# Transposing the rounded inner activations by one DMA per tile instead of eight TensorE transposes, with the down products placed later

## The chip, the cores and the metric

The kernel runs on one core of a Trainium2 chip. The metric is the device time of one execution in microseconds. Before the change it is 463.06 us, the median of 3 runs (461.25 to 463.54). One execution was recorded by the hardware profiler; everything called "the trace" below is that execution.

## The reference, cut to what matters

The model is a gated recurrence followed by a quantised feed-forward layer, both with a residual. The recurrence runs over 256 time steps for 16 sequences of width 256:

```python
x = x + xattn(layernorm(x), ctx, ctx)          # below
x = x + ffn(layernorm(x))

def step(carry, xs):                           # 256 of these, one after the other
    r, state = carry
    r = decay * r + kt * vt
    inp = (qt * r) @ Wi.T + bi
    gate = sigmoid(inp @ Wg.T + bg)
    blended = gate * state + (1.0 - gate) * inp
    state = tanh(blended @ A.T + inp @ Bm.T)
    return (r, state), state @ Wo.T + bo

def act_quant(x):
    scale = 127.0 / clip(max(abs(x), axis=-1), 1e-5)
    return clip(round(x * scale), -128, 127) / scale

def ffn(x):                                    # weights are quantised to -1, 0, 1 times a scale
    g = silu(act_quant(x) @ wq(w_gate).T)      # 256 -> 1024
    u = act_quant(x) @ wq(w_up).T
    h = g * u
    return act_quant(h) @ wq(w_down).T         # 1024 -> 256
```

The change concerns only the last line: how `h`, rounded to whole numbers, gets from "one row per position" to "one column per position", the form in which the down product needs it.

## The kernel before, in words

**Tiles and phases.** The 16 x 256 positions are cut into 32 tiles of 8 time steps x 16 sequences, 128 positions each. A tile passes through a software pipeline over several phases; phase `off` (from -3 to 34) works on several tiles at once. Tile `off` ("now") goes through its 8 recurrence steps. Tile `off+1` ("front") gets its input and gate products. Tiles `off+2` and `off+3` are normalised, and their part of `r` is scanned. Tile `off-1` ("back") gets its output product, second norm, quantisation and gate and up products. Tile `off-2` ("h") finishes `h`, its maximum, its rounding (`h_round`) and its transpose. Tile `off-3` ("last") gets its down product and is stored.

**Steps.** Each phase is cut into 8 steps, s = 0 to 7. Every engine's program is written out by hand as a loop over phases and steps, so the order in which an engine works is exactly the order of the code; nothing reorders it. Engines wait for each other through counting semaphores (`after(engine, semaphore, tile)`), and a waiting instruction holds all that is behind it on its engine.

**One recurrence step.** ScalarE writes the 16 new states (`state`, L393, tanh). VectorE multiplies them by the gate and rounds to fp16 (`kept_hi`, L515). GpSimd computes the same product in f32 (`kept`, L250) and the rounding remainder (`kept_lo`, L254); at s = 3 VectorE does this instead. TensorE adds 12 products with `kept_hi` and 8 with `kept_lo` into the bank `z` (L726), and the next tanh reads it. The other work is placed between these: on TensorE, "the slot of step s" is what stands behind the 20 products of step s and ahead of those of step s+1.

**The feed-forward tail.** At s = 4 ScalarE writes `h_round` = h x scale + a magic number (L432), whose low 16 bits are an fp16 number. At s = 6 TensorE transposes these fp16 halves in eight 128 x 128 pieces into the PSUM bank `front` (L848). At s = 7 ScalarE takes the magic number off and writes the transposed `hq_t` in bf16 (L454). In the next phase TensorE does the eight down products (`down_part`, L739 to L748). `DOWN_BLOCKS` (L67) says in the slot of which step each of the eight blocks stands: block 0 at s = 1, block 1 at s = 2, blocks 2 to 7 at s = 4. VectorE scales and adds the result to `x_out` at s = 6 (L690).

**The DMA queue of SyncE (SP).** Per phase SP issues, in this order: `x_in` and `ctx_in` of tile `off+3`, `x_res` of tile `off`, and the store of tile `off-3`, which waits for `x_out` at s = 6. `ctx_in` is read by ScalarE at s = 2 (`scan_in`, L416).

## Time and profile before

| | |
|---|---|
| time, median of 3 runs | 463.06 us (461.25 to 463.54) |
| time of the profiled execution | 463.07 us |
| its span, first to last instruction | 461.1 us |
| TensorE: matmul / weight load busy | 416.4 us (90%) / 366.4 us (79%) |
| VectorE busy | 383.7 us (83%) |
| ScalarE busy | 232.0 us (50%) |
| GpSimd busy | 227.0 us (49%) |
| mean granted TensorE clock | 0.961 of full speed |

Busy time is the sum of an engine's instruction durations. Matmuls overlap each other and their ends are modelled, so a TensorE at 90% is not necessarily full. A timeline row gives the start in us, the duration in us, the engine, the line of the kernel, the operation, what it writes and reads with their shapes, and how many neighbouring instructions are merged in it; in square brackets, if the engine was idle ahead of it, for how long and what ended the wait. PE is TensorE's matmul side, PEld its weight loads, DVE VectorE, ACT ScalarE, POOL GpSimd, SPq the DMA-issuing side of SyncE.

### The profile page before, as it was taken

How to read it: one execution, taken by the hardware profiler on the slowest of the kernel's cores; microseconds unless marked ns; L12 is line 12 of the kernel's file. 1: busy time of each engine (PE TensorE's matmuls, PEld its weight loads, DVE VectorE, ACT ScalarE, POOL GpSimd, SP SyncE). 2: the span in 40 equal slices, each digit the busy share in tenths (PEclk: the TensorE clock that was granted, in tenths of full speed). 3: DMA queues.
4: the chain of work that ended last, by engine and by line, in shares of the span. 5: the costliest groups of instructions: out<-in, count | busy, mean ns of one | idle time of the engine just before them, and what ended most of it. 6: DMA issues, size and time to landing. Idle time of an engine off the chain costs nothing. (4 is left out here: it accounts for less than half of the span.)

```text
span 461.1 us, 18664 instructions
## 1 busy us (share of the span) xinstructions
PE 416.4 (90%) x7174; PEld 366.4 (79%) x7174; DVE 383.7 (83%) x1408; ACT 232.0 (50%) x628; POOL 227.0 (49%) x650
## 2 busy tenths in 40 slices
PE   1889999999999999999999999999999999999852
PEld 1778778888898888888888888888888888898531
DVE  4665988988998888898898888888898888887663
ACT  2555555555555455555455455555455455555432
POOL 2234555555545555555555555555545555544410
PEclk9956999999999999999999999999999999999787
DMA  7801101110111111111011111111011111000000
GB/s 216 321 2 37 36 4 47 48 49 15 36 47 49 48 49 47 48 50 32 26 41 49 49 48 48 47 41 49 22 37 48 49 47 50 24 26 26 14 11 23
DMA packets 20248, 22.56 MB, mean 49 GB/s; under 512 B 2624, under 2 KB 19136, under 8 KB 19776
## 3 DMA queue, kind: packets, MB, share of 16 engines
q1 hardware_dynamic: 19584, 20.33, 14.1%
q8 instruction: 56, 0.92, 0.8%
q10 hardware_dynamic: 576, 1.05, 0.7%
q14 instruction: 32, 0.26, 0.2%
HBM read 17.17 MB, written 4.19 MB: 46 GB/s over the span
## 5 line engine op out<-in xcount | busy, mean ns | idle before, releaser
L393 ACT ACTIVATE state<-z_bank 128x32 f32<-128x32 f32 x256 | 50.6, 198 | 191.4 <-PE z_bank L726 187.4
L726 PEld LDWEIGHTS z_bank<-kept_hi,a_part 128*128 128x128 bf16 x3072 | 110.4, 96 | 25.3 <-DVE kept_hi L515 13.5
L726 PE MATMUL z_bank<-kept_hi,a_part 128*128 128x16 f16 x3072 | 115.5, 170 | 4.9 <-DVE kept_hi L515 4.8
L250 POOL TENSOR_TENSOR kept<-state,scaled_gate 128x32 f32<-128x32 f32 x224 | 58.8, 263 | 110.7 <-ACT state L393 110.2
L726 PE MATMUL z_bank<-kept_lo,a_part 128*128 128x16 f16 x2048 | 89.9, 170 | 16.0 <-POOL kept_lo L254 15.9
L254 POOL TENSOR_TENSOR kept_lo<-kept,kept_hi 128x32 f16<-128x32 f32 x224 | 75.2, 336 | 43.2 <-DVE kept_hi L515 33.2
L726 PEld LDWEIGHTS z_bank<-kept_lo,a_part 128*128 128x128 bf16 x2048 | 69.4, 96 | 19.8 <-POOL kept_lo L254 18.9
L528 DVE SCALAR_TENSOR_TENSOR h<-g_bank,gu_step,sig 128x256 f32<-128x256 f32 (+1 forms) x96 | 54.5, 568 | 15.7 <-ACT sig L379 15.7
L515 DVE TENSOR_TENSOR kept_hi<-state,scaled_gate 128x32 f16<-128x32 f32 x256 | 48.0, 187 | 22.8 <-ACT state L393 21.7
L538 DVE TENSOR_TENSOR h<-h,u_bank 128x256 f32<-128x256 f32 x128 | 53.2, 417 | 11.6 <-PE u_bank L731 11.3
L379 ACT ACTIVATE sig<-g_bank,gu_step 128x512 f32<-128x512 f32 x64 | 44.0, 688 | 10.5 <-PE g_bank L731 10.5
L547 DVE TENSOR_REDUCE h_max<-h 128x1 f32<-128x256 f32 (+1 forms) x96 | 48.4, 504 | 0.4 <-issue 0.3
L745 PE MATMUL down_bank<-w_q,hq_t 128*128 128x256 bf16 x256 | 43.4, 276 | 1.1 <-ACT hq_t L454 1.1
L731 PE MATMUL u_bank<-w_q,yq_t 128*128 128x512 bf16 x128 | 44.1, 389 | 0.0
L318 POOL TENSOR_TENSOR var<-mv,eps 128x1 f32<-128x1 f32 x64 | 13.6, 213 | 56.9 <-DVE mv L587 44.1
L432 ACT ACTIVATE h_round<-h,h_scale 128x1024 f32<-128x1024 f32 x32 | 36.6, 1143 | 9.7 <-DVE h_scale L624 9.6
L731 PE MATMUL g_bank<-w_q,yq_t 128*128 128x512 bf16 x128 | 39.6, 392 | 0.9 <-ACT yq_t L439 0.9
L710 PE MATMUL front<-inp,wg_sb 128*128 128x128 f32 x256 | 38.7, 297 | 0.9 <-ACT inp L409 0.9
L320 POOL TENSOR_TENSOR rstd<-var,minus_half 128x1 f32<-128x1 f32 x64 | 36.8, 575 | 5.0
L710 PE MATMUL front<-ret,wi_sb 128*128 128x128 f32 x256 | 38.0, 294 | 1.2 <-DVE ret L664 1.0
L717 PE MATMUL z_bank<-inp,bm_sb 128*128 128x128 f32 x256 | 38.1, 294 | 0.0
L717 PE MATMUL z_bank<-cand,a_sb 128*128 128x128 f32 x256 | 37.2, 291 | 0.0
(79 smaller groups left out, 750.5 us busy)
## 6 DMA issues: line engine op xcount, KB each, us to landing
x_in<-x SPq DMA_DIRECT2D x32, 128.0 KB, 2.2
ctx_in<-ctx_t SPq DMA_DIRECT2D x32, 128.0 KB, 2.3
x_res<-x SPq DMA_DIRECT2D x32, 128.0 KB, 2.3
out<-x_out SPq DMA_DIRECT2D x32, 128.0 KB, 1.7
w_f<-w_gate SPq DMA_DIRECT2D x1, 1024.0 KB, 5.1
w_f<-w_up SPq DMA_DIRECT2D x1, 1024.0 KB, 7.1
w_f<-w_down SPq DMA_DIRECT2D x1, 1024.0 KB, 9.1
wg_sb<-wg ACTq DMA_DIRECT2D x1, 256.0 KB, 3.3
```

The costliest lines, as they stand in the source:

```text
L250: ops.tensor_tensor(kept[:, :, :], state_before(eng, tile, s), scaled_gate[tile[1] % 2][:, :, s, :], ALU.mult).then_inc(kept_done[s], 1)
L254: ops.tensor_tensor(kept_lo[:, :, :], kept[:, :, :], kept_hi[:, :, :], ALU.subtract).then_inc(lo_done[s], 1)
L379: nc.scalar.activation(sig[:, n * HALF:(n + 1) * HALF], g_bank[n][:, :], ACT.Sigmoid, scale=step[:, 0:1]).then_inc(sig_done[n], 1)
L393: nc.scalar.activation(state[b][:, :, s, :], z[b][:, :, s, :], ACT.Tanh).then_inc(state_done[s], 1)
L515: nc.vector.tensor_tensor(kept_hi[:, :, :], state_before(dve, tile, s), scaled_gate[tile[1] % 2][:, :, s, :], ALU.mult).then_inc(hi_done[s ...
L528: nc.vector.scalar_tensor_tensor(h[:, at:to], g_bank[half][:, at - half * HALF:to - half * HALF], step[:, 0:1], sig[:, at:to], ALU.mult, A ...
L538: nc.vector.tensor_tensor(part, part, u_bank[n][:, at:at + QUARTER], ALU.mult).then_inc(up_done[q], 1)
L547: nc.vector.tensor_reduce(h_max[:, n:n + 1], h[:, at:to], AX.X, ALU.max, apply_absolute_value=True).then_inc(h_max_done[n], 1)
L710: last = nc.tensor.matmul(out_ps[:, n, :], weights[:, k, n * P:(n + 1) * P], moving[:, k, :], start=(k == 0), stop=(k == KB - 1))
L717: last = nc.tensor.matmul(z_bank[b][:, n * P:(n + 1) * P], weights[:, k, n * P:(n + 1) * P], moving[:, k, :], start=(start and k == 0), st ...
L726: last = nc.tensor.matmul(z[tile[1] % 2][:, n, s, :], a_part[part][:, k, n * P:(n + 1) * P], kept_part[:, k, :], start=False, stop=True, s ...
L731: return nc.tensor.matmul(ps[:, :], yq_t[:, k, :], weights[:, k, n * HALF:(n + 1) * HALF], start=(k == 0), stop=(k == KB - 1))
```

## The change

The transpose of the rounded `h` is done by a DMA. ScalarE at s = 7 now takes the magic number off `h_round` in SBUF and writes `hq`, bf16, not transposed. SP then issues one DMA transpose of the whole 128 x 1024 tile from `hq` to `hq_t`, behind the store of its phase and ahead of the next phase's loads. The eight TensorE transposes at s = 6 are gone. TensorE waits for the DMA ahead of block 0 of the down products. The blocks now stand in the slots of s = 2 (0, 1), s = 3 (2, 3) and s = 4 (4 to 7). In the diff `after_turn` is the wait for the DMA, and `turned_tile` is tile `off-2`.

```diff
--- before.py
+++ after.py
@@ -64,7 +64,7 @@
 
 
 MAGIC_16 = MAGIC + F16_BITS
-DOWN_BLOCKS = ((), (0,), (1,), (), (2, 3, 4, 5, 6, 7))
+DOWN_BLOCKS = ((), (), (0, 1), (2, 3), (4, 5, 6, 7))
 KEPT_ON_VECTOR = 3
 UNROLLED = 4
 
@@ -150,6 +150,7 @@
         h_top, h_clip, h_inv, h_scale = (sb(n, [P, 1]) for n in ("h_top", "h_clip", "h_inv", "h_scale"))
         d_step = pair("d_step", [P, 1])
         h_round = sb("h_round", [P, INNER])
+        hq = sb("hq", [P, INNER], BF16)
         hq_t = sb("hq_t", [P, JB, P], BF16)
         x_out = pair("x_out", [P, DIM])
 
@@ -161,7 +162,6 @@
         xn_t = front[:, 0:DIM].rearrange("p (k t b) -> p k t b", k=KB, b=BATCH)
         inp_ps = front[:, DIM:2 * DIM].rearrange("p (k n) -> p k n", k=KB)
         gate_ps = front[:, 0:DIM].rearrange("p (k n) -> p k n", k=KB)
-        h_t = front[:, :].bitcast(F16).rearrange("p (j n) -> p j n", j=JB)
         wo_ps = [zb[:, DIM:2 * DIM] for zb in z_bank]
         y_t = g_bank[0][:, :].bitcast(F16)[:, 0:DIM].rearrange("p (k n) -> p k n", k=KB)
         down_ps = down_bank[:, 0:DIM]
@@ -206,8 +206,8 @@
         up_done = sems("up_done", 4)
         h_top_done, h_clip_done, h_inv_done, h_scale_done, d_step_done, h_round_done = (
             sem(n) for n in ("h_top_done", "h_clip_done", "h_inv_done", "h_scale_done", "d_step_done", "h_round_done"))
-        h_t_done, hq_t_done, down_done, x2_copied, out_done = (
-            sem(n) for n in ("h_t_done", "hq_t_done", "down_done", "x2_copied", "out_done"))
+        hq_done, hq_t_done, down_done, x2_copied, out_done = (
+            sem(n) for n in ("hq_done", "hq_t_done", "down_done", "x2_copied", "out_done"))
 
         def active(tile):
             base, off = tile
@@ -231,6 +231,12 @@
             if not isinstance(count, int) or count > 0:
                 eng.wait_ge(pair_of_sems[off % 2], count)
 
+        def after_turn(eng, tile, back_by=0):
+
+            base, off = tile
+            if base + off - back_by >= 0:
+                eng.wait_ge(hq_t_done, 16 * (base + off - back_by + 1))
+
         def phases(eng, phase):
 
             for p in range(FIRST_PHASE, END_PHASE):
@@ -268,7 +274,7 @@
                              ctx_t[base + off, :, :]).then_inc(ctx_loaded[b], 16)
 
             def phase(base, off):
-                early, now, stored_tile = (base, off + 3), (base, off), (base, off - 3)
+                early, now, turned_tile, stored_tile = (base, off + 3), (base, off), (base, off - 2), (base, off - 3)
                 if active(early):
                     load_front(early)
                 if isinstance(base, int) and off == FIRST_PHASE:
@@ -291,6 +297,11 @@
                     after(sp, out_done, stored_tile)
                     sp.dma_start(out[base + (off - 3), :, :], x_out[(off - 3) % 2][:, :]).then_inc(
                         stored[(off - 3) % 2], 16)
+                if active(turned_tile):
+
+                    after(sp, hq_done, turned_tile)
+                    after(sp, down_done, turned_tile, 1)
+                    sp.dma_start_transpose(hq_t[:, :, :], hq[:, :]).then_inc(hq_t_done, 16)
             phases(sp, phase)
 
             for b in range(2):
@@ -428,8 +439,8 @@
 
                         after(act, h_scale_done, h_tile)
 
-                        after(act, h_t_done, h_tile, 1)
-                        nc.scalar.activation(h_round[:, :], h[:, :], ACT.Copy, bias=MAGIC_16,
+                        after(act, hq_done, h_tile, 1)
+                        nc.scalar.activation(h_round[:, :], h[:, :], ACT.Copy, bias=MAGIC,
                                              scale=h_scale[:, 0:1]).then_inc(h_round_done, 1)
                     if s == 5 and active(back_tile):
 
@@ -448,10 +459,10 @@
                         sigmoid(back_tile, 0, gu_step[1 - b])
                     if s == 7 and active(h_tile):
 
-                        after(act, h_t_done, h_tile)
-
-                        after(act, down_done, h_tile, 1)
-                        nc.scalar.activation(hq_t[:, :, :], h_t, ACT.Copy, bias=-F16_MAGIC).then_inc(hq_t_done, 1)
+                        after(act, h_round_done, h_tile)
+
+                        after_turn(act, h_tile, 1)
+                        nc.scalar.activation(hq[:, :], h_round[:, :], ACT.Copy, bias=-MAGIC).then_inc(hq_done, 1)
             phases(act, phase)
 
         @block.vector
@@ -739,7 +750,7 @@
             def down_part(tile, blocks):
                 for j in blocks:
                     if j == 0:
-                        after(pe, hq_t_done, tile)
+                        after_turn(pe, tile)
 
                         after(pe, out_done, tile, 1)
                     last = nc.tensor.matmul(down_ps, hq_t[:, j, :], wdown_q[:, j, :], start=(j == 0),
@@ -765,8 +776,6 @@
                         if static and off == -1:
                             pe.wait_ge(attn_w[0], 16)
                         after(pe, ret_done, front_tile)
-
-                        after(pe, hq_t_done, last_tile)
                         product(inp_ps, wi_sb, ret[:, :, :, :].rearrange("p k t b -> p k (t b)"), wi_done)
                     if static and (off, s) in TOTAL_AT:
 
@@ -839,15 +848,6 @@
 
                         after(pe, yq_t_done, back_tile)
                         inner_product(back_tile, wgate_q, g_bank[0], 0, g_done[0])
-                    if s == 6 and active(h_tile):
-                        after(pe, h_round_done, h_tile)
-
-                        after(pe, ret_done, next_tile)
-                        after(pe, gate_done, front_tile)
-                        for j in range(JB):
-                            last = nc.tensor.transpose(h_t[:, j, :], low_half(h_round)[:, j * P:(j + 1) * P],
-                                                       ident_f16[:, :])
-                        last.then_inc(h_t_done, 1)
                     if s == 7 and active(back_tile):
                         after(pe, up_done[1], back_tile, 1)
                         inner_product(back_tile, wup_q, u_bank[0], 0, u_done[0])
```

TensorE, one steady phase of before, from the slot of s = 1 to the slot of s = 4 (L726 are the recurrence products, L745 the down products, L793 the output product, L717 the Bm product, L819 the transposes of `xn`):

```order
157 L793 MATMUL z_bank<-wo_sb,state 128x256 x2
158 L745 MATMUL down_bank<-w_q,hq_t 128x256
159 L726 MATMUL z_bank<-kept_hi,a_part 128x16 x12
160 L726 MATMUL z_bank<-kept_lo,a_part 128x16 x8
161 L710 MATMUL front<-inp,wg_sb 128x128 x4
162 L745 MATMUL down_bank<-w_q,hq_t 128x256
163 L726 MATMUL z_bank<-kept_hi,a_part 128x16 x12
164 L726 MATMUL z_bank<-kept_lo,a_part 128x16 x8
165 L717 MATMUL z_bank<-inp,bm_sb 128x128 x4
166 L726 MATMUL z_bank<-kept_hi,a_part 128x16 x12
167 L726 MATMUL z_bank<-kept_lo,a_part 128x16 x8
168 L745 MATMUL down_bank<-w_q,hq_t 128x256 x6
```

The same stretch of the changed kernel (its L756 are the down products, L737 the recurrence products):

```order
154 L802 MATMUL z_bank<-wo_sb,state 128x256 x2
155 L737 MATMUL z_bank<-kept_hi,a_part 128x16 x12
156 L737 MATMUL z_bank<-kept_lo,a_part 128x16 x8
157 L721 MATMUL front<-inp,wg_sb 128x128 x4
158 L756 MATMUL down_bank<-w_q,hq_t 128x256 x2
159 L737 MATMUL z_bank<-kept_hi,a_part 128x16 x12
160 L737 MATMUL z_bank<-kept_lo,a_part 128x16 x8
161 L728 MATMUL z_bank<-inp,bm_sb 128x128 x4
162 L756 MATMUL down_bank<-w_q,hq_t 128x256 x2
163 L737 MATMUL z_bank<-kept_hi,a_part 128x16 x12
164 L737 MATMUL z_bank<-kept_lo,a_part 128x16 x8
165 L756 MATMUL down_bank<-w_q,hq_t 128x256 x4
```

Counted in blocks, the recurrence products of step 2 have one block fewer ahead of them, those of step 3 as many as before, those of step 4 two more, and those of step 5 as many as before.

SyncE's DMA queue, one phase of the changed kernel; without the row of the transpose it is the order of before:

```order
57 L294 DMA x_res1<-x 128x256
58 L298 DMA out<-x_out0 128x256
59 L304 DMA_TRANSPOSE hq_t<-hq 128x8x128
60 L271 DMA x_in1<-x 128x256
61 L273 DMA ctx_in1<-ctx_t 128x256
62 L294 DMA x_res0<-x 128x256
```

The loads of the next phase's tiles now stand behind the transpose, which itself waits for `hq`, written at s = 7.

## Rows read from the trace of the kernel before

**Rows 1.** The page: busy us by engine; the down products (busy, mean ns of one, idle).

```profile
PE 416.4 (90%) x7174; PEld 366.4 (79%) x7174; DVE 383.7 (83%) x1408; ACT 232.0 (50%) x628; POOL 227.0 (49%) x650
...
L745 PE MATMUL down_bank<-w_q,hq_t 128*128 128x256 bf16 x256 | 43.4, 276 | 1.1 <-ACT hq_t L454 1.1
```

**Rows 2.** Busy time over one phase: length, engines, granted clock, DMA share.

```profile
236.50:249.36 12.86, 12.36 (x226) 11.07 (x226) 11.52 (x43) 6.78 (x19) 6.97 (x21) 1.00 0.14 43
```

**Rows 3.** The waits: who waited for whom, total us, times, longest.

```profile
ACT state L393 <- PE z_bank L726: 187.4, 227, 2.1
```

**Rows 4.** Timeline of a steady phase, slot of s = 2 to step 6.

```profile
249.29 0.10 PEld L745 LDWEIGHTS down_bank<-w_q,hq_t 128*128 128x128 bf16 x1
...
251.49 0.81 PE L745 MATMUL down_bank<-w_q,hq_t 128*128 128x256 bf16 x6
251.67 0.20 ACT L393 ACTIVATE state<-z_bank 128x32 f32<-128x32 f32 x1 [0.76 <-PE z_bank L726]
...
251.91 0.19 DVE L515 TENSOR_TENSOR kept_hi<-state,scaled_gate 128x32 f16<-128x32 f32 x1
...
252.26 0.46 PEld L726 LDWEIGHTS z_bank<-kept_hi,a_part 128*128 128x128 bf16 x12
252.29 0.31 POOL L254 TENSOR_TENSOR kept_lo<-kept,kept_hi 128x32 f16<-128x32 f32 x1
...
252.65 0.27 PEld L726 LDWEIGHTS z_bank<-kept_lo,a_part 128*128 128x128 bf16 x8
...
253.66 0.20 DVE L515 TENSOR_TENSOR kept_hi<-state,scaled_gate 128x32 f16<-128x32 f32 x1
```

**Rows 5.** Timeline, step 7 to step 0 of the phase before that.

```profile
243.58 0.48 DVE L528 SCALAR_TENSOR_TENSOR h<-g_bank,gu_step,sig 128x256 f32<-128x256 f32 x1 [0.39 <-ACT sig L379]
...
243.79 0.20 ACT L393 ACTIVATE state<-z_bank 128x32 f32<-128x32 f32 x1 [0.24 <-PE z_bank L726]
...
243.88 1.02 ACT L454 ACTIVATE hq_t<-front 128x1024 bf16<-128x1024 f16 x1
...
244.09 0.19 DVE L515 TENSOR_TENSOR kept_hi<-state,scaled_gate 128x32 f16<-128x32 f32 x1
```

**Rows 6.** Timeline, step 6 to step 7, around the eight transposes.

```profile
255.30 0.65 PEld L848 LDWEIGHTS front<-ident_f,h_round 128*128 128x128 f16 x8
...
255.90 0.25 POOL L254 TENSOR_TENSOR kept_lo<-kept,kept_hi 128x32 f16<-128x32 f32 x1
255.91 0.41 PEld L726 LDWEIGHTS z_bank<-kept_hi,a_part 128*128 128x128 bf16 x12
...
256.25 0.27 PEld L726 LDWEIGHTS z_bank<-kept_lo,a_part 128*128 128x128 bf16 x8
```

**Rows 7.** The DMA issues: KB each, median us from issue to landing.

```profile
ctx_in<-ctx_t SPq DMA_DIRECT2D x32, 128.0 KB, 2.3
...
out<-x_out SPq DMA_DIRECT2D x32, 128.0 KB, 1.7
...
w_f<-w_down SPq DMA_DIRECT2D x1, 1024.0 KB, 9.1
wg_sb<-wg ACTq DMA_DIRECT2D x1, 256.0 KB, 3.3
...
wo_sb<-wo ACTq DMA_DIRECT2D x1, 256.0 KB, 5.9
```

**Rows 8.** Timeline: the reader of `ctx_in`, and an issue of it.

```profile
248.70 0.41 ACT L416 ACTIVATE scan_in<-ctx_in 128x256 f32<-128x256 f32 x1
...
250.19 0.20 ACT L393 ACTIVATE state<-z_bank 128x32 f32<-128x32 f32 x1 [1.09 <-PE z_bank L726]
...
256.05 0.45 SPq L267 DMA_DIRECT2D ctx_in<-ctx_t  x1
```

**Rows 9.** Timeline of the end: rounding and down products of the last tile.

```profile
453.58 1.15 ACT L432 ACTIVATE h_round<-h,h_scale 128x1024 f32<-128x1024 f32 x1 [3.79 <-DVE h_scale L624]
...
456.52 1.89 PE L745 MATMUL down_bank<-w_q,hq_t 128*128 128x256 bf16 x8 [1.12 <-ACT hq_t L454]
```

## The prediction

> **What bounds the kernel now.** I read the page first, for the engines: TensorE 90% busy, VectorE 83%, ScalarE and GpSimd half idle [rows 1]. Then one steady phase: all of those I looked at are 12.86 us long, with TensorE's matmuls busy for 12.36 us of it, VectorE for 11.52 us, the granted clock at 1.00 and the DMA engines at 0.14 [rows 2]. 32 tiles x 12.86 us is 411 us of the span's 461, so what a phase gains or loses counts about 30 times. Third, the waits: the longest by far is the tanh waiting for the recurrence products, 187.4 us in 227 waits [rows 3]. That says only that the recurrence goes through TensorE, not what makes TensorE late. For that I read the timeline of one phase step by step, asking at each step what released the recurrence products. The reader is to see three regimes.
>
> From the slot of s = 0 to step 5 TensorE runs without a gap: the products of a step start when the work of the slot ahead of them is through. At step 5 a second limit lies right beside it. The tanh of step 4 ends at 251.67 + 0.20 = 251.87; `kept_hi` starts at 251.91; GpSimd's `kept_lo` ends at 252.29 + 0.31 = 252.60, and the loads of its products start at 252.65, with no reserve [rows 4]. VectorE is then packed until the `kept_hi` of step 6 at 253.66 [rows 4].
>
> At step 7 the eight transposes hold TensorE: their loads run from 255.30 for 0.65 us, and those of the recurrence follow at 255.91. But GpSimd's `kept_lo` ends at 255.90 + 0.25 = 256.15 and its products load at 256.25 [rows 6]: at most 0.1 us behind TensorE comes GpSimd.
>
> At step 0 the releaser is VectorE: `kept_hi` starts at 244.09, when the silu product ends (243.58 + 0.48 = 244.06), and that one had waited for ScalarE's sigmoid, not for the transposes [rows 5]. The tanh of step 7 ended at 243.99.
>
> **The change part by part.** The sum is made against the profiled execution, 463.07 us (span 461.1 us by the table, and 2.0 around it), which is the median of the runs, 463.06.
>
> The transposes removed. They take 0.65 us of TensorE per phase [rows 6]. Without them the products of step 7 with `kept_hi` start earlier, but those with `kept_lo` can start at most 256.25 - 256.15 = 0.1 us earlier, less the time of a signal: where `kept_lo` was already limiting it took 252.65 - 252.60 = 0.05 us [rows 4], so 0.05 us are to be had. Then the next `kept_hi` waits for VectorE's silu product, which does not move [rows 5]. I take 0 for this part, with 0.05 x 30 phases = 1.5 us of gain as its best end while these two rows limit, and the full 0.65 us x 30 = 19.5 us if they did not (a rival).
>
> The down blocks moved. Six blocks take 0.81 us of which the last one's run is 0.276, so one block costs (0.81 - 0.276) / 5 = 0.107 us in the stream [rows 1, 4]. The products of step 4 have two more blocks ahead of them, so the tanh of step 4 comes 0.214 us later. TensorE is as far as before again ahead of step 5, but the chain is not: tanh, `kept`, `kept_lo` had no reserve at step 5, and VectorE has none up to the `kept_hi` of step 6. So 0.214 us is not given back. The block taken from ahead of step 2 gives nothing: TensorE has the same work ahead of step 3 as before. 29 phases hold both a recurrence and down products: 29 x 0.214 = +6.2 us. Bounds: 0 if a later slot absorbs it, 29 x 0.25 = 7.3 if the block ahead of step 2 brings a small loss of its own.
>
> ScalarE. The new `hq` reads f32 from SBUF and writes SBUF, as `h_round` does in 1.15 us for the same shape [rows 9], where the PSUM form took 1.02 us [rows 5]. From 243.88 it ends at 245.03, ahead of the tanh of step 0. Nothing in a phase; if that cover were gone, 0.13 x 30 = 4 us.
>
> The transpose and its wait. No row of before shows a DMA transpose. The wait stands on TensorE ahead of block 0, and the whole recurrence is queued behind it. `hq` is there at 245.03. The second block's weights load at 249.29 [rows 4]; one block fewer ahead, block 0 is now due at 249.18. So the DMA may take 249.18 - 245.03 = 4.15 us from the end of `hq` to the signal, and each us more costs 29 us. From both sides: a 128 KB store lands in 1.7 us; a 1 MB load took 9.1 us; a 128 KB load takes 2.3 us; the 256 KB loads, the same bytes as `hq`, took 3.3 to 5.9 us, the longer ones while other weights were moving [rows 7]. In the steady phase the DMA engines are 0.14 busy [rows 2], so the nearest row is 3.3 us, and I take that: hidden, with 0.85 us to spare. The ends 1.7 and 9.1 stay for the range: 0 and (9.1 - 4.15) x 29 = 144 us.
>
> The Trainium skill, "Advanced Engine Details and Errata", section X-Bar Transpose (TRN2), says that transpose DMAs on this chip are as fast as regular ones; by that the 3.3 us would hold, and the sum with it. "VectorE: DVE Perf Modes", section The three transpose paths, speaks against the change: it gives 1309 ns for one 128 x 128 bf16 block by DMA and 390 ns on TensorE. Here eight TensorE transposes together take 0.65 us of the stream [rows 6], far less than eight times 390 ns; if the DMA went at eight times its figure, the estimate would be 10.5 us, 6.3 us late in each phase, and a time of about 660 us. No run so far shows which holds.
>
> SP's queue. The next `x_in` and `ctx_in` now wait for `hq`. At 0.45 us an issue [rows 8], the transpose, `x_in`, then `ctx_in` go out from 245.03 on, `ctx_in` at about 246.0, landing at 248.3. ScalarE reads it at 248.70 [rows 8]. If it is late, the tanh of step 3 (250.19) suffers once `scan_in` (0.41 us) starts after 249.78 [rows 8]. Hidden, with 1.5 us of reserve.
>
> The end. For the last tile nothing hides the chain. Before, from the end of `h_round` (454.73) to the down products (456.52) it is 1.79 us [rows 9]; after, `hq` 1.15 + DMA 3.3 = 4.45. That is +2.7 us (1.1 to 8.5 by the two ends).
>
> Sum: 463.07 + 0 + 6.2 + 2.7 = 472.0 us.
>
> **The rivals.**
> Transpose late: TensorE stands ahead of block 0 in every phase. For it: 5.9 us was seen for the same bytes [rows 7], and a transpose scatters what a copy moves in rows. Against it: that was a load at the start, when the other weights were moving too. At 5.9 us: 1.75 x 29 = 51, and 2.6 more at the end: 525 us. At 9.1 us: 144 and 5.8: 621 us.
>
> Loads late: the transpose is in time, but `ctx_in` goes through the same DMA engines and only starts when the transpose is through: 245.03 + 3.3 + 2.3 = 250.63, 0.85 us after 249.78. 29 x 0.85 = 25: 497 us. Against it: 2.3 us is from issue, most of which could pass beside the transpose.
>
> Faster, because TensorE is the bound: matmuls busy for 12.36 of 12.86 us [rows 2] say that 0.65 us less work makes the phase shorter. It needs VectorE and GpSimd to follow, and they hold steps 6, 7 and 0 by at most 0.1 us of reserve [rows 5, 6]. In full: 463.1 - 19.5 + 2.7 = 446 us. It decides from a gain of 0.17 us per phase on (5 us to cover the end and the bound), about a quarter of the transposes.
>
> No change: the two blocks more ahead of step 4 are absorbed, and 0.05 us is gained at step 7: 463.1 - 1.5 + 2.7 = 464.3 us. Against it: the rows of step 5.
>
> **How the numbers follow.** Within 0.5%, 2.3 us, this kernel's runs can't tell a change from none. Hidden and slower by the blocks and the end (472): 0.42, its own range 467 to 480. Transpose late, 4.15 to 6.6 us (up to 545): 0.20; later than that: 0.12. Loads late: 0.06. No change: 0.09. Faster: 0.11. So faster 0.11, same 0.09, slower 0.80. The range 460 to 545 leaves out some 0.07 below (most of the faster case) and 0.12 above.
>
> **What would show it.** In the trace after: the DMA transpose's row with its time to landing, 3.3 us; no wait of the down products for it except at the end; a phase of 13.08 us in place of 12.86, with the growth between the tanh of step 3 and that of step 5, and nothing gained between steps 6 and 0; `hq` at 1.15 us; `scan_in` not waiting for `ctx_in`; some 2.7 us more from the last `h_round` to the last down products. I am wrong if TensorE waits for the DMA in each phase (then the DMA's time is the term that I mis-sized), or if the phase is shorter than 12.8 us (then the two limits that I read beside TensorE weren't fixed).

## The result, and the profile after

The changed kernel takes 469.45 us, the median of 4 runs (467.15 to 470.83), beside 463.15 us (461.25 to 463.54) for the kernel before in the same session. The ratio is 1.014 with a 95% interval of 1.0114 to 1.0166: slower by 6.3 us. The forecast was 472.0 us, in a range from 460 to 545. The profiled execution of the changed kernel is the slowest of its four (470.83 us), so a sum over its phases comes out some 1.4 us above the median.

| | before | after |
|---|---|---|
| time, median | 463.15 us | 469.45 us |
| span of the profiled execution | 461.1 us | 468.9 us |
| TensorE matmul / weight load busy | 416.4 / 366.4 us | 411.4 / 347.7 us |
| mean granted TensorE clock | 0.961 | 0.960 |
| bytes moved by the DMA engines | 22.56 MB | 30.92 MB |

The page of the changed kernel, the busy times and the DMA part, answers to [rows 1, 7]:

```profile
PE 411.4 (88%) x6857; PEld 347.7 (74%) x6918; DVE 383.1 (82%) x1408; ACT 234.3 (50%) x628; POOL 225.6 (48%) x650
...
DMA packets 54038, 30.92 MB, mean 66 GB/s; under 512 B 36416, under 2 KB 52928, under 8 KB 53568
...
x_in<-x SPq DMA_DIRECT2D x32, 128.0 KB, 2.7
ctx_in<-ctx_t SPq DMA_DIRECT2D x32, 128.0 KB, 2.5
...
hq_t<-hq SPq DMA_TRANSPOSE x32, 3.1
```

TensorE's weight loads fell by 18.7 us and the kernel still became slower. The last row is the transpose: 3.1 us from issue to landing, where I had taken 3.3.

The waits of the changed kernel (who waited for whom, total us, times, longest) tell where the transpose is felt:

```profile
ACT scan_in L427 <- DMA ctx_in<-ctx_t: 35.6, 28, 4.6
...
PEld down_bank L756 <- DMA hq_t<-hq: 12.6, 6, 6.4
```

TensorE waited for the transpose six times: in three of the 29 full phases, by 0.6 to 0.7 us each, and three times in the draining ones, the last for 6.4 us at the very end. ScalarE waited for `ctx_in` 28 times. Before, `ctx_in` was late only at the start.

To see what a phase lost, I took the start of every tanh from the timelines and the distance from one to the next, median over phases 5 to 28 (step 2 means from the tanh of step 2 to that of step 3). The experiments, explained in the next section, are measured in the same way:

| us | 0 | 1 | 2 | 3 | 4 | 5 | 6 | 7 | phase, median | phase, mean |
|---|---|---|---|---|---|---|---|---|---|---|
| before | 1.68 | 1.69 | 1.59 | 1.48 | 1.38 | 2.22 | 1.38 | 1.44 | 12.86 | 12.91 |
| after | 1.64 | 1.60 | 1.70 | 1.69 | 1.37 | 2.21 | 1.33 | 1.44 | 12.98 | 13.16 |
| blocks_only | 1.69 | 1.60 | 1.70 | 1.70 | 1.37 | 2.21 | 1.38 | 1.44 | 13.08 | 13.11 |
| no_turn_old_blocks | 1.64 | 1.69 | 1.59 | 1.48 | 1.38 | 2.21 | 1.32 | 1.44 | 12.75 | 12.79 |
| no_turn_new_blocks | 1.64 | 1.60 | 1.70 | 1.70 | 1.37 | 2.21 | 1.32 | 1.44 | 12.98 | 13.00 |
| turn_unread | 1.64 | 1.60 | 1.80 | 1.60 | 1.38 | 2.21 | 1.33 | 1.44 | 12.99 | 13.13 |
| loads_first | 1.64 | 1.60 | 1.70 | 1.70 | 1.37 | 2.21 | 1.33 | 1.44 | 12.99 | 13.09 |
| blocks_balanced | 1.64 | 1.60 | 1.70 | 1.48 | 1.38 | 2.21 | 1.33 | 1.44 | 12.81 | 12.99 |
| loads_first_balanced | 1.64 | 1.60 | 1.70 | 1.48 | 1.38 | 2.21 | 1.33 | 1.44 | 12.78 | 12.90 |
| loads_first_later | 1.64 | 1.60 | 1.52 | 1.70 | 1.38 | 2.21 | 1.32 | 1.44 | 12.80 | 12.84 |
| turn_twice | 1.64 | 1.60 | 3.60 | 1.29 | 1.47 | 2.21 | 1.33 | 1.44 | 14.57 | 14.60 |
| turn_halves | 1.64 | 1.60 | 3.03 | 1.29 | 1.47 | 2.21 | 1.33 | 1.44 | 14.02 | 14.07 |

Three things stand in the second row. Steps 2 and 3 grew by 0.11 and 0.21 us, and step 1 shrank by 0.09: the moved blocks. Steps 6 and 0 shrank by 0.05 and 0.04: a gain that I had put at zero. And the mean lies 0.18 us above the median, where before it lay 0.05 above: in 9 of the 29 full phases step 2 takes 1.84 to 2.66 us. One of those, phase 15, in the timeline of the changed kernel:

```profile
222.96 1.23 SPq L304 DMA_TRANSPOSE hq_t<-hq  x1
224.24 1.11 SPq L271 DMA_DIRECT2D x_in<-x  x1
225.39 0.43 SPq L273 DMA_DIRECT2D ctx_in<-ctx_t  x1
...
226.47 0.20 ACT L404 ACTIVATE state<-z_bank 128x32 f32<-128x32 f32 x1 [0.88 <-PE z_bank L737]
...
228.81 0.42 ACT L427 ACTIVATE scan_in<-ctx_in 128x256 f32<-128x256 f32 x1 [2.14 <-DMA ctx_in<-ctx_t]
...
229.13 0.18 ACT L404 ACTIVATE state<-z_bank 128x32 f32<-128x32 f32 x1
229.34 0.19 DVE L526 TENSOR_TENSOR kept_hi<-state,scaled_gate 128x32 f16<-128x32 f32 x1 [0.86 <-ACT state L404]
```

And the phase after it, where nothing is lost:

```profile
236.57 1.23 SPq L304 DMA_TRANSPOSE hq_t<-hq  x1
237.85 0.58 SPq L271 DMA_DIRECT2D x_in<-x  x1
238.47 0.44 SPq L273 DMA_DIRECT2D ctx_in<-ctx_t  x1
...
241.12 0.42 ACT L427 ACTIVATE scan_in<-ctx_in 128x256 f32<-128x256 f32 x1 [0.84 <-DMA ctx_in<-ctx_t]
...
241.78 0.20 ACT L404 ACTIVATE state<-z_bank 128x32 f32<-128x32 f32 x1 [0.24 <-PE z_bank L737]
```

What these rows show is the reserve. Even in the good phase ScalarE is free again at 241.54, 0.24 us ahead of the tanh that must start at 241.78; in the 17 full phases that load tiles and lose nothing it is up to 0.7 us, in one of them nothing at all. In the bad one the issue of `x_in` takes 1.11 us instead of 0.58, and `ctx_in` lands later after its own issue too (3.39 us instead of 2.62), so the tanh of step 3, and the whole recurrence with it, waits behind `scan_in`. TensorE didn't wait for the transpose in that phase.

### The profile page after: what moved, and what is told of

Its sections match the earlier page's. It is cut to its first block and busy times, and to the rows that moved or that the text cites. A ratio compares the mean times of both kernels' runs of the same rounds, so it can differ in the third digit from the quotient of the medians.

```text
span 468.9 us, 18094 instructions
## 1 busy us (share of the span) xinstructions
PE 411.4 (88%) x6857; PEld 347.7 (74%) x6918; DVE 383.1 (82%) x1408; ACT 234.3 (50%) x628; POOL 225.6 (48%) x650
## 2 busy tenths in 40 slices
DMA packets 54038, 30.92 MB, mean 66 GB/s; under 512 B 36416, under 2 KB 52928, under 8 KB 53568
## 3 DMA queue, kind: packets, MB, share of 16 engines
q10 hardware_dynamic: 576, 1.05, 0.7%
## 5 line engine op out<-in xcount | busy, mean ns | idle before, releaser
L737 PEld LDWEIGHTS z_bank<-kept_hi,a_part 128*128 128x128 bf16 x3072 | 106.4, 96 | 48.1 <-DVE kept_hi L526 37.6
L737 PE MATMUL z_bank<-kept_hi,a_part 128*128 128x16 f16 x3072 | 116.0, 170 | 9.6 <-DVE kept_hi L526 6.0
L737 PE MATMUL z_bank<-kept_lo,a_part 128*128 128x16 f16 x2048 | 90.9, 171 | 17.1 <-POOL kept_lo L260 16.1
L737 PEld LDWEIGHTS z_bank<-kept_lo,a_part 128*128 128x128 bf16 x2048 | 68.9, 96 | 25.7 <-POOL kept_lo L260 19.2
L756 PE MATMUL down_bank<-w_q,hq_t 128*128 128x256 bf16 x256 | 43.5, 276 | 10.5 <-DMA hq_t<-hq 10.5
L721 PE MATMUL front<-inp,wg_sb 128*128 128x128 f32 x256 | 37.7, 292 | 0.9 <-ACT inp L420 0.9
L742 PE MATMUL g_bank<-w_q,yq_t 128*128 128x512 bf16 x97 | 32.8, 395 | 3.2 <-ACT yq_t L450 0.9
L721 PEld LDWEIGHTS front<-ret,wi_sb 128*128 128x128 f32 x256 | 32.6, 200 | 2.2 <-issue 2.2
```

The lines of the kernel that those rows point to most:

```text
L721: last = nc.tensor.matmul(out_ps[:, n, :], weights[:, k, n * P:(n + 1) * P], moving[:, k, :], start=(k == 0), stop=(k == KB - 1))
L737: last = nc.tensor.matmul(z[tile[1] % 2][:, n, s, :], a_part[part][:, k, n * P:(n + 1) * P], kept_part[:, k, :], start=False, stop=True, s ...
L756: last = nc.tensor.matmul(down_ps, hq_t[:, j, :], wdown_q[:, j, :], start=(j == 0), stop=(j == JB - 1))
```

## The experiments

The times stand beside the median of the kernel before on the same chip: 462.18 us for the first four, 462.78 us for the next three, 463.25 us for the last four.

**What the eight TensorE transposes cost on the path.**

```diff
-                        nc.scalar.activation(hq[:, :], h_round[:, :], ACT.Copy, bias=-MAGIC).then_inc(hq_done, 1)
+                        nc.scalar.activation(hq_t[:, :, :].rearrange("p j n -> p (j n)"), h_round[:, :], ACT.Copy,
+                                             bias=-MAGIC).then_inc(hq_done, 1)
-                    sp.dma_start_transpose(hq_t[:, :, :], hq[:, :]).then_inc(hq_t_done, 16)
-DOWN_BLOCKS = ((), (), (0, 1), (2, 3), (4, 5, 6, 7))
+DOWN_BLOCKS = ((), (0,), (1,), (), (2, 3, 4, 5, 6, 7))
```

> Leaves the transpose of the rounded activations out altogether: ScalarE writes them untransposed into the buffer that the down products read; the down blocks stand where they stood before. It shows what the eight TensorE transposes cost on the path. Theory (steps 6 to 0 are held by GpSimd and VectorE): a phase of 12.77 us instead of 12.86, so 29 x 0.09 = 2.6 us less, and 1.1 us less at the end: 459.4 us. Rival (TensorE's work is the bound): 0.65 us less per phase, about 443 us.

Measured: 457.05 us (456.84 to 458.18), ratio 0.9889 (0.9865 to 0.9913): 5.1 us less than before. The theory had 3.7 us (459.4), the rival 20, so the theory's limits hold and its size was too small. By the spans, 461.1 and 455.6 us, 0.9 us of it come ahead of phase 4, 2.8 us in phases 4 to 28 (12.86 to 12.75 us each), 0.65 us up to the last tanh and 1.1 us behind it.

**The same with the new slots.** The edit is the one above without its last two lines.

> As the last one, without any transpose, but with the down blocks where the change puts them. Theory: the two blocks more ahead of step 4 are not given back, 0.214 us per phase, 29 x 0.214 = 6.2 us above the last one: 465.6 us, and no wait for a DMA anywhere. Rival (the blocks cost nothing, the DMA's traffic lengthens steps 2 to 4): 459.4 us, as the last one.

Measured: 463.62 us (462.47 to 464.09), ratio 1.0022 (1.0007 to 1.0038): 6.6 us above the last one (6.1 by the ratios), with 6.2 forecast. The theory holds, and steps 0 to 7 are those of the changed kernel's median phase to 0.01 us without any DMA transpose in it.

**The slots alone, in the kernel before.**

```diff
-DOWN_BLOCKS = ((), (0,), (1,), (), (2, 3, 4, 5, 6, 7))
+DOWN_BLOCKS = ((), (), (0, 1), (2, 3), (4, 5, 6, 7))
```

> The kernel before with nothing changed but the slots of the down blocks. Theory: +0.214 us per phase, 463.1 + 6.2 = 469.3 us; the growth is between the tanh of step 3 and that of step 4. Rival (a later slot absorbs it): 463.1 us.

Measured: 468.77 us (468.50 to 469.45), ratio 1.0142 (1.0121 to 1.0162): 6.6 us, and the rival falls. The median phase is 13.08 us. The four kernels, with and without transposes, with the old and the new slots, form a square: by the medians the slots cost 6.6 us on either side of it, and the transposes 5.1 us (468.77 to 463.62, 462.18 to 457.05). The two parts add.

**The transpose's traffic without its wait.** TensorE reads the untransposed `hq`; the DMA runs all the same. The wait for the down products of the tile before moves from SP's queue to ScalarE's `hq`, since that is now the buffer they read.

```diff
-                    last = nc.tensor.matmul(down_ps, hq_t[:, j, :], wdown_q[:, j, :], start=(j == 0),
+                    last = nc.tensor.matmul(down_ps, hq[:, j * P:(j + 1) * P], wdown_q[:, j, :], start=(j == 0),
-                        after_turn(pe, tile)
+                        after(pe, hq_done, tile)
```

> The changed kernel, but TensorE reads the untransposed activations and so never waits for the DMA transpose, which still runs on SP's queue at its place. Theory (in 9 of the 29 phases the changed kernel's step from the tanh of step 2 to that of step 3 takes 1.8 to 2.7 us instead of 1.70, because ctx_in, behind the transpose, is late on ScalarE): these phases stay, some 4 us over the kernel without any transpose: 469 us. Rival (TensorE's wait for the transpose makes them): they go, 465.5 us.

Measured: 466.75 us (464.37 to 467.35), ratio 1.0085 (1.0057 to 1.0112), 3.1 us above the kernel without a transpose; the theory said 4, the rival 0. ScalarE's wait for `ctx_in` is there as in the changed kernel:

```profile
ACT scan_in L426 <- DMA ctx_in<-ctx_t: 38.0, 28, 3.2
```

The long phases are there too, though TensorE has no DMA to wait for: step 2 takes over 1.78 us in 13 of phases 5 to 28, and the median rises to 1.80, with step 3 shorter by 0.10. I take it that TensorE's backlog catches a tanh that is only a little late; that is not shown apart.

**The loads ahead of the transpose.**

```diff
                 if active(early):
                     load_front(early)
+                if active((base, off - 3)):
+                    after(sp, hq_done, (base, off - 3))
+                    after(sp, down_done, (base, off - 3), 1)
+                    sp.dma_start_transpose(hq_t[:, :, :], hq[:, :]).then_inc(hq_t_done, 16)
-                if active(turned_tile):
-                    after(sp, hq_done, turned_tile)
-                    after(sp, down_done, turned_tile, 1)
-                    sp.dma_start_transpose(hq_t[:, :, :], hq[:, :]).then_inc(hq_t_done, 16)
```

> The changed kernel with the next phase's x_in and ctx_in issued ahead of the DMA transpose instead of behind it. Theory: ScalarE no longer waits for ctx_in, the long steps from tanh 2 to tanh 3 go, some 4 us less than the changed kernel: 465.5 us. Rival (the transpose itself is late in those phases, TensorE waits for it): they stay, 469 us; should the loads now run beside the transpose and slow it, more than 469 us.

Measured: 467.67 us (467.42 to 469.33), ratio 1.0121 (1.0101 to 1.0141). Against the changed kernel's ratio of 1.014 that is some 0.9 us less, not 4, with intervals that overlap. The mechanism shows in the trace, the size doesn't. The waits of this kernel:

```profile
ACT scan_in L427 <- DMA ctx_in<-ctx_t: 5.8, 2, 3.3
...
PEld down_bank L756 <- DMA hq_t<-hq: 12.6, 6, 6.3
```

The 28 waits for `ctx_in` are down to the 2 of the start. But TensorE's wait for the transpose in phases 5, 12 and 22 stays: step 2 takes 2.37, 2.30 and 2.24 us there, and in these three it had been late beside `ctx_in` in the changed kernel as well (in phase 22, for instance, the transpose landed 4.79 us after its issue). The mean phase falls from 13.16 to 13.09 us, where the 9 long phases gone would have made it 13.00. Both theories held in part.

**The blocks balanced again.**

```diff
-DOWN_BLOCKS = ((), (), (0, 1), (2, 3), (4, 5, 6, 7))
+DOWN_BLOCKS = ((), (), (0, 1), (), (2, 3, 4, 5, 6, 7))
```

> The changed kernel with down blocks 0 and 1 at s = 2 and 2 to 7 at s = 4, so that the products of step 4 have as many blocks ahead of them as before the change. Theory: the 0.214 us of the two blocks come back in the 20 or so phases where nothing is late, 4 to 6 us: 464.5 us. Rival (the order of the blocks costs nothing): 469.4 us.

Measured: 466.34 us (465.61 to 466.65), ratio 1.0083 (1.0064 to 1.0103), some 2.6 us less than the changed kernel by the ratios. Step 3 is back at 1.48 us, so the order of the blocks does cost time, but the whole falls short of the forecast 4 to 6 us. By the profiles the mean phase is 0.17 us shorter, 4.9 us over 29 phases; step 2 is long in 9 of phases 5 to 28 here too, and the changed kernel's profile is its slowest run.

**Both.**

> Both edits: loads ahead of the transpose, blocks 2 to 7 at s = 4. Theory: what is left against the kernel before is +2.4 us from the last tile's transpose, less 0.5 us in the draining phases and less 29 x 0.09 us at steps 6 and 0: 462.4 us. Rival (the two edits remove the same time): 465 us.

Measured: 463.21 us (461.86 to 465.28), ratio 1.0020 (1.0004 to 1.0036): hardly above the kernel before. The theory holds within 0.8 us.

**More time for the transpose.** Loads first, and

```diff
+DOWN_BLOCKS = ((), (), (), (0, 1), (2, 3, 4, 5, 6, 7))
```

> Loads ahead of the DMA transpose as in loads_first_balanced, and the down blocks a step later: 0 and 1 at s = 3, 2 to 7 at s = 4, so that the transpose has one step (1.6 us) more. Theory: the three phases in which TensorE still waited 0.4 to 0.7 us for the transpose go, and the growth of 0.11 us ahead of step 3 with them; phases of 12.75 us as without any transpose, 3 us over that kernel at the end of the run and 1 us at its first transpose: 461 us. Rival (the transpose's traffic costs time by itself, wherever it is waited for): 463.2 us, as loads_first_balanced.

Measured: 462.35 us (461.27 to 463.23), ratio 0.9979 (0.9967 to 0.9991). That lies between theory (461) and rival (463.2). The trace has three waits of TensorE for the transpose, none of them in a full phase:

```profile
PEld down_bank L756 <- DMA hq_t<-hq: 10.7, 3, 5.7
ACT scan_in L427 <- DMA ctx_in<-ctx_t: 6.1, 2, 3.8
```

The mean phase is 12.84 us, against 12.79 without any transpose and with the old slots: 1.4 us over 29 phases, in which the slots have a part too. So in the full phases the DMA's traffic by itself costs little here; what it costs depends on what stands behind it on the queue and on the slot of its reader.

**The last tile on TensorE.** As above, and for tile 31 alone the fp16 trick, the eight TensorE transposes at s = 6 and the copy at s = 7 of the kernel before.

```diff
-                        nc.scalar.activation(h_round[:, :], h[:, :], ACT.Copy, bias=MAGIC,
+                        nc.scalar.activation(h_round[:, :], h[:, :], ACT.Copy, bias=MAGIC_16 if off - 2 == TILES - 1 else MAGIC,
+                    if s == 6 and off - 2 == TILES - 1:
+                        after(pe, h_round_done, h_tile)
+                        for j in range(JB):
+                            last = nc.tensor.transpose(h_t[:, j, :], low_half(h_round)[:, j * P:(j + 1) * P],
+                                                       ident_f16[:, :])
+                        last.then_inc(h_t_done, 1)
```

> As loads_first_later, and the last tile is transposed by TensorE as before the change, since nothing hides its DMA. Theory: 2.4 us less than loads_first_later: 458.6 us, faster than both kernels. Rival (the end of the run is bound by its last store or the norm chain of the tile before): 461 us, as loads_first_later.

Measured: 460.62 us (459.21 to 462.61), ratio 0.9945 (0.9920 to 0.9970): 2.6 us faster than the kernel before, 9 us faster than the changed one by the ratios, and the fastest here that does the whole computation. The saving against the last one is 1.6 us by the ratios, of 2.4 expected, and the two intervals just overlap. By the profiles the stretch behind the last tanh shrank by 2.0 us (27.17 to 25.16).

**The transpose twice.** A second one into a buffer that nobody reads, right behind the first.

```diff
                     sp.dma_start_transpose(hq_t[:, :, :], hq[:, :]).then_inc(hq_t_done, 16)
+                    sp.dma_start_transpose(spare[:, :, :], hq[:, :]).then_inc(spare_done, 16)
```

> The changed kernel with a second DMA transpose of the same tile into a buffer that nobody reads, right behind the first: the suspected cost on SP's queue and the DMA engines, doubled. In the changed kernel ctx_in comes 0.24 us ahead of the point from which the tanh of step 3 is late. Theory: it is now 1.3 us later or more (the 1.23 us of the second issue), so 1.05 us late in each of 27 phases: 28 us more, 497 us. Rival (the loads don't hang on the transpose): 469.5 us.

Measured: 506.85 us (504.23 to 508.53), ratio 1.0933 (1.0895 to 1.0972). The direction is the theory's and the rival falls, but it is 10 us more than I worked out. ScalarE's wait for `ctx_in` goes from 35.6 to 82.3 us. A phase of it on SP's queue:

```profile
242.17 1.23 SPq L309 DMA_TRANSPOSE hq_t<-hq  x1
243.44 2.41 SPq L310 DMA_TRANSPOSE spare<-hq  x1
245.90 0.72 SPq L274 DMA_DIRECT2D x_in<-x  x1
246.67 0.45 SPq L276 DMA_DIRECT2D ctx_in<-ctx_t  x1
...
249.57 0.42 ACT L433 ACTIVATE scan_in<-ctx_in 128x256 f32<-128x256 f32 x1 [3.71 <-DMA ctx_in<-ctx_t]
```

The second issue takes 1.34 us in the median and up to 2.41 us, and what stands behind it lands later still. With no reserve left, no part of a late landing is hidden any more. The granted clock is also lower here (0.91 from 160 to 240 us, where the changed kernel has 1.00). How the 10 us divide between these was not told apart.

**The transpose in halves.**

```diff
-                    sp.dma_start_transpose(hq_t[:, :, :], hq[:, :]).then_inc(hq_t_done, 16)
+                    sp.dma_start_transpose(hq_t[:, 0:4, :], hq[:, 0:HALF]).then_inc(hq_t_done, 16)
+                    sp.dma_start_transpose(hq_t[:, 4:8, :], hq[:, HALF:INNER]).then_inc(second_done, 16)
```

> The changed kernel with the DMA transpose cut into two of four blocks each, TensorE waiting for the second ahead of block 4. It measures how issue and landing go with size. Theory (both go with the bytes, over a fixed part): 0.62 us an issue, the first half there after 2.4 us instead of 3.1; ctx_in no later than before, about 469 us. Rival (both are fixed costs per transfer): 1.23 us an issue and 3.1 us to landing for a half, ctx_in 1.3 us later, near turn_twice.

Measured: 494.57 us (493.37 to 498.52), ratio 1.0688 (1.0649 to 1.0727). The view of the tile `hq_t` gives the issues (shortest, median, longest ns) and the time to landing:

```profile
L306 SPq DMA_TRANSPOSE hq_t<-hq x32: 1195/1197/1959, 63.8 to 484.6; - x32
L307 SPq DMA_TRANSPOSE hq_t<-hq x32: 1244/1264/2510, 65.1 to 485.8; - x32
...
DMA to landing us min/median/max: 2.4/2.5/4.7
```

and of the changed kernel:

```profile
L304 SPq DMA_TRANSPOSE hq_t<-hq x32: 1232/1232/2298, 64.9 to 461.2; - x32
...
DMA to landing us min/median/max: 3.0/3.1/5.0
```

The issue of a half takes as long as that of the whole, 1.20 against 1.23 us: there the rival was right, and it sets the time, since `ctx_in` is one issue later in every phase. The landing does go with size, as the theory had it: 2.5 us for 128 KB, 3.1 us for 256 KB. The time is 12 us below that of `turn_twice`, which also moves the bytes twice.

## Why the prediction came out where it did

The direction, and 469.45 us beside 472.0, are right. Of the steps behind it two missed, by 5.1 and by 3.1 us in opposite directions, so that the forecast came within 2.6 us is partly luck.

**Transposes removed: taken as 0, measured -5.1 us (mis-sized).** The best end that I had set was 1.5 us. The limit of GpSimd at step 7 was read rightly: 0.05 us come back there (1.38 to 1.33). But I then let VectorE's silu product swallow it at step 0 [rows 5]. In the changed kernel it doesn't:

```profile
247.06 0.20 ACT L404 ACTIVATE state<-z_bank 128x32 f32<-128x32 f32 x1 [1.39 <-PE z_bank L737]
...
248.23 0.48 DVE L539 SCALAR_TENSOR_TENSOR h<-g_bank,gu_step,sig 128x256 f32<-128x256 f32 x1 [0.40 <-ACT sig L390]
248.38 0.20 ACT L404 ACTIVATE state<-z_bank 128x32 f32<-128x32 f32 x1 [0.19 <-PE z_bank L737]
...
248.68 0.19 DVE L526 TENSOR_TENSOR kept_hi<-state,scaled_gate 128x32 f16<-128x32 f32 x1
...
249.37 0.27 PEld L737 LDWEIGHTS z_bank<-kept_lo,a_part 128*128 128x128 bf16 x8
249.56 0.97 PEld L721 LDWEIGHTS front<-ret,wi_sb 128*128 128x128 f32 x8
```

`kept_hi` starts 0.30 us after the tanh of step 7 (248.38 to 248.68), just as before (243.79 to 244.09 [rows 5]), while the silu product stands where it stood against the tanh of step 6. `kept_hi` now starts 0.03 us ahead of the silu product's end (248.71), where before it started 0.03 us behind it; at steps 0 to 2, where VectorE is packed, it starts 0.08 us ahead of the end of the instruction before it. The two had been that close, and I had named the wrong one. The other 0.04 us, at step 0, are a wait that the diff removes and that I did not price: the input product L710 used to wait for ScalarE to empty the bank `front` (its copy ended at 244.90). Its weights loaded 0.24 us after those of `kept_lo`; here it is 0.19 us (249.37 to 249.56). That this wait is the cause is read from the rows, not tried alone. By the spans phases 4 to 28 give 2.8 us. Phases 29 to 31 give 0.65 us, of which 0.35 us are more than 0.10 us a phase and were not traced to a row. The stretch behind the last tanh gives 1.1 us; that part was not left out of the forecast altogether, since its term for the end set the new chain against an old one that held the last tile's transposes. The rest, 0.9 us, lies ahead of phase 4, where weights are prepared. Phase 4 starts at 76.9 us in the two kernels without any transpose and between 77.2 and 79.0 us in the others (79.3 and 79.9 us with two transposes a tile); that the transposes make this difference is not shown, and of it I claim nothing.

**Down blocks moved: +6.2 us, measured +6.6 us, twice.** The phase of 13.08 us that I had named is exactly that of the kernel with nothing else changed. I had placed the growth at step 3 alone; it is 0.11 us at step 2 and 0.21 at step 3, less 0.09 at step 1: one block per step was priced at 0.107 us, and 0.09 to 0.11 us is what it measures in these steps.

**`hq` on ScalarE: taken as 1.15 us, measured 1.05 us,** hidden as said.

**The transpose: 3.3 us taken, 3.1 measured, hidden in 26 of 29 full phases.** Two statements of the Trainium skill stood beside this term. By the rule of the Trainium skill, "Advanced Engine Details and Errata", section X-Bar Transpose (TRN2), transposes are as fast as regular DMAs: the trace agrees for the landing, 3.1 us beside 3.5 us for the plain 256 KB load `wg_sb` of the same trace, and not for the issue, 1.23 us beside 0.43 to 0.45. By the Trainium skill, "VectorE: DVE Perf Modes", section The three transpose paths, one block takes 1309 ns; as an estimate for eight in one DMA that gave 10.5 us, and the measurement decides against reading it so: four more blocks cost 0.6 us (2.5 to 3.1).

**Loads behind the transpose: "hidden, with 1.5 us of reserve" was wrong.** This is the second step that missed. I gave the transpose the issue time of a plain load, 0.45 us [rows 8]; it takes 1.23 us, the `x_in` behind it 0.58, and the loads land 0.2 to 0.5 us later. Of the 1.5 us, 0.93 went into the two issues and some 0.3 into the later landing of `ctx_in` (median 2.57 us after its issue, before 2.29). The 0.1 to 0.7 us left are used up in the nine long phases: in eight of them `ctx_in` lands 3.15 to 3.68 us after its issue, and in three (5, 15 and 18) an issue is long. Its cost is 3.1 us (turn_unread against no_turn_new_blocks). I had a rival for late loads, but by another mechanism: data that queues on the DMA engines behind the transpose. What used up the steady reserve is mostly the issuing, and the kernel with halves shows it alone: the same bytes with one issue more cost 25 us. The irregular late landings need no transpose: in the kernel before, too, `ctx_in` landed 3.17 to 3.79 us after its issue in 5 of phases 5 to 28 (8 with the changed kernel), and its reserve hid them. Whether the steady 0.3 us is data queueing behind the transpose was not told apart.

**The end: +2.7 us, measured +2.4 us.** From the end of `h_round` to the last down products it was 1.79 us [rows 9] and is now 464.30 - 460.09 = 4.21 us:

```profile
458.94 1.15 ACT L443 ACTIVATE h_round<-h,h_scale 128x1024 f32<-128x1024 f32 x1 [4.15 <-DVE h_scale L635]
...
460.12 1.06 ACT L465 ACTIVATE hq<-h_round 128x1024 bf16<-128x1024 f32 x1
461.20 1.23 SPq L304 DMA_TRANSPOSE hq_t<-hq  x1
464.30 1.89 PE L756 MATMUL down_bank<-w_q,hq_t 128*128 128x256 bf16 x8 [6.13 <-DMA hq_t<-hq]
```

Added up from the experiments: -5.1 (transposes) + 6.6 (blocks) + 3.1 (traffic and queue) leaves 466.75 us, which is turn_unread; the rest to 469.45 us, 2.7 us (2.5 by the ratios), is TensorE's own wait, at the end and in three phases. The sum closes only to about 1 us: by the profiles the stretch behind the last tanh alone is 3.3 us longer than in turn_unread (27.08 against 23.74). Of the rivals, "transpose late" happened in three phases by 0.6 to 0.7 us, and "faster, because TensorE is the bound" holds for a sixth of the 0.65 us per phase.

What stays open in part is why an issue on SP's queue is now and then 0.3 to 1.4 us longer and a landing 0.9 to 1.9 us later, the transpose's in phases 5, 12 and 22 (4.84 to 4.96 us) and `ctx_in`'s in others. Long issues are no property of the transpose. In the timeline of the kernel before, an issue of `ctx_in` took

```profile
243.18 1.28 SPq L267 DMA_DIRECT2D ctx_in<-ctx_t  x1
```

against 0.45 us a phase later [rows 8]. There it had the reserve that the change took away.

The traces show what both go with. The DMA part of the profile lists queues of the kind "instruction" beside the kernel's own. While `ctx_in` of the long phase 22 was on its way in the changed kernel, from 317.07 to 320.73 us, two of their packets started (packets, MB, share of the 16 DMA engines):

```profile
q8 instruction: 1, 0.02, 1.6%
q14 instruction: 1, 0.01, 0.6%
...
ctx_in<-ctx_t SPq DMA_DIRECT2D x1, 128.0 KB, 3.6
```

In phase 17, from 251.45 to 253.70 us, there was none, and it landed after 2.2 us. Counted over the loads and transposes of phases 5 to 28 in all traces here, `ctx_in` took over 3.0 us to land 84 times, each time with such a packet in flight; without one it never did, in 143 landings. The transpose of a whole tile took over 3.4 us 68 times with one and never in 81 without. All 96 issues that were over 0.2 us longer than usual had one in flight too. Another 85 landings of `ctx_in` had one and were not late. So the irregular part appears only beside transfers on these queues. No run changes them, so they are a likely cause and not a tested one.

## What to carry to other kernels

Price a move in an in-order stream by its place: here two small products more ahead of a step whose reader has no reserve cost more (6.6 us) than the eight transposes that were removed gave (5.1 us). A DMA put into a queue is paid for by what stands behind it, so count its own issue time and not that of the plain transfers around it, and put loads whose inputs are ready ahead of a transfer that has to wait. When two releasers lie within 0.03 us of each other, don't call either of them the limit.

## What the runs showed of the hardware

A DMA transpose from SBUF to SBUF held SP's issuing side for 1.20 us at 128 KB and 1.23 us at 256 KB, against 0.34 to 0.45 us for a plain 128 KB transfer. It landed 2.5 and 3.1 us after its issue. The page counts 33,792 packets under 512 B more than before, 1056 for each of the 32 tiles, and over the 3.1 us from one issue to its landing the DMA engines are 0.60 busy (the last but one number; ahead of it stands the granted clock, 1.00):

```profile
236.57:239.67 3.10, 3.05 (x53) 2.73 (x50) 2.81 (x10) 1.51 (x5) 1.00 (x4) 1.00 0.60 116
```

The slowest of the 32 transposes took 5.0 us to land, and the longest issue was 2.3 us. Landings of `ctx_in` and of the transpose were late, and issues long, only while a packet of an "instruction" queue was in flight. ScalarE's copy of 128 x 1024 f32 from SBUF took 1.05 us into bf16 and 1.15 us into f32. The Trainium skill, "DMA: Bandwidth & Descriptors", section Issuing engines are not separate DMA queues, calls the sequencer's issue time "usually small relative to the DMA itself"; for this transpose it is 1.23 of 3.1 us, and for its halves 1.20 of 2.5.
